# A perceiver block on one core: 64-row context transposes around the scores, weighted sums side by side, gate logits by four products

## The diff under test

In the pair loop each context transpose of 128 rows becomes two of 64 rows (one for each half of the array), in two blocks with a semaphore (`t_crossed`) between them. The two halves are put around other work: low part 0 between the two blocks of the odd item's weights, low part 1 behind the odd scores, high part 0 ahead of the last scores and high part 1 behind them. Each block starts with `apart`, a nop. Both `weigh` calls stand side by side behind low part 1. In the expert stage the gate's high and low weights lie in one tile `WG`, so the product with the high activations makes both columns at once (16 wide), and VectorE adds the two halves with a reduction.

```diff
-                    def transpose_low(n, k, loads):
-                        pe.wait_ge(ctx_in[k], loads)
-                        reach(pe, t_lo, n * 2)
+                    def transpose_low(n, k, loads, h):
+                        if h == 0:
+                            pe.wait_ge(ctx_in[k], loads)
+                            reach(pe, t_lo, n * 2)
+                        else:
+                            pe.wait_ge(t_crossed, n * 2 + 1)
+                        apart(pe)
                         for x in range(2):
                             for t in range(KT):
-                                o = (x * KT + t) * P
-                                last = nc.tensor.transpose(psT[:, o:o + P], CXl[k][:, x, t, :], ident[:])
-                        last.then_inc(t_done, 1)
+                                o = (x * KT + t) * P + 64 * h
+                                last = nc.tensor.transpose(psT[:, o:o + 64], CXl[k][ROWS[h], x, t, :], ident[ROWS[h], ROWS[h]])
+                        last.then_inc(t_done if h else t_crossed, 1)
-                    def transpose_high(n, k):
-
-                        pe.wait_ge(t_lo, n * 2 + 1)
+                    def transpose_high(n, k, h):
+
+                        if h == 0:
+                            pe.wait_ge(t_lo, n * 2 + 1)
+                        else:
+                            pe.wait_ge(t_crossed, n * 2 + 2)
+                        apart(pe)
                         for t in range(KT):
-                            last = nc.tensor.transpose(psT[:, t * P:t * P + P], CXh[k][:, t].rearrange("p x c -> p (x c)"), ident[:])
-                        last.then_inc(t_done, 1)
+                            o = t * P + 64 * h
+                            last = nc.tensor.transpose(psT[:, o:o + 64], CXh[k][ROWS[h], t].rearrange("p x c -> p (x c)"), ident[ROWS[h], ROWS[h]])
+                        last.then_inc(t_done if h else t_crossed, 1)
...
                             transpose_weights(a - 1, 1, 0)
+                        if before(p, NP - 2):
+                            transpose_low(p + 2, j, i * LOADS + 2 * LOADS, 0)
+                        if after(p, 0):
+                            transpose_weights(a - 1, 1, 1)
+                        scores(a + 1, 1, p, j, 0)
+                        if before(p, NP - 2):
+                            transpose_low(p + 2, j, i * LOADS + 2 * LOADS, 1)
+                        if after(p, 0):
                             if j == 1:
                                 reach(pe, fin_step, i * 3)
                             weigh(0, 1 - j, 0 if j else 2)
-                            transpose_weights(a - 1, 1, 1)
-                        scores(a + 1, 1, p, j, 0)
-                        if before(p, NP - 2):
-                            transpose_low(p + 2, j, i * LOADS + 2 * LOADS)
-                        if after(p, 0):
                             pe.wait_ge(pt_act, p * 2)
                             pe.wait_ge(pt_dve, p * 2)
                             weigh(1, 1 - j, 1 if j else 3)
...
                             values(p + 1, 1 - j, 0)
+                        if before(p, NP - 2):
+                            transpose_high(p + 2, j, 0)
                         scores(a + 1, 1, p, j, 1)
+                        if before(p, NP - 2):
+                            transpose_high(p + 2, j, 1)
                         if j == 0 and after(i, 0):
                             finish(i - 1, p * 2 + 4)
-                        if before(p, NP - 2):
-                            transpose_high(p + 2, j)
                         if more:
                             values(p + 1, 1 - j, 1)
...
-                            nc.vector.tensor_tensor(lg[:], psG[:, 0:E], gate_b[:], ALU.add).then_inc(F["lg_read"], 1)
+                            nc.vector.tensor_reduce(lgs[:], psG[:, 0:2 * E].rearrange("p (w e) -> p e w", w=2), AX.X, ALU.add).then_inc(F["lg_read"], 1)
                             wait(dve, "lg_read", s + 1)
+                            nc.vector.tensor_tensor(lg[:], lgs[:], gate_b[:], ALU.add).then_inc(F["lg_ready"], 1)
+                            wait(dve, "lg_ready", s + 1)
...
-                            split_mm(psG[:, 0:E], [((gh[:, c], gl[:, c]), (WGh[:, c], WGl[:, c])) for c in range(DC)]).then_inc(F["lg_done"], 1)
+                            for c in range(DC):
+                                nc.tensor.matmul(psG[:, 0:2 * E], gh[:, c], WG[:, c], start=c == 0, stop=False, skip_group_check=True)
+                                last = nc.tensor.matmul(psG[:, 0:E], gl[:, c], WG[:, c, 0:E], start=False, stop=c == DC - 1, skip_group_check=True)
+                            last.then_inc(F["lg_done"], 1)
```

More of the change, by code:

```diff
@@ L404, in perceiver_kernel @@
                      "pt_dve", "pv_done", "recip_done", "rst_ready", "pst_ready", "rt_done", "fin_step",
-                     "w2_in", "w2_hi", "wo_in", "wo_hi", "pads", "k_crossed", "v_crossed", "pt_crossed", "m_copied")
+                     "w2_in", "w2_hi", "wo_in", "wo_hi", "pads", "k_crossed", "v_crossed", "pt_crossed", "m_copied", "t_crossed")
             (t_done, t_hi, t_lo, k_done, k_hi, k_lo, q_ready, key_ready, v_done, v_evac, s_done, clipped,
              m_free, exp_done, pl_copied, pt_done, pt_act, pt_dve, pv_done, recip_done, rst_ready, pst_ready,
-             rt_done, fin_step, w2_in, w2_hi, wo_in, wo_hi, pads, k_crossed, v_crossed, pt_crossed, m_copied) = (sem(n, cross) for n in names)
+             rt_done, fin_step, w2_in, w2_hi, wo_in, wo_hi, pads, k_crossed, v_crossed, pt_crossed, m_copied, t_crossed) = (sem(n, cross) for n in names)
             psK, psP, psS, psO, psM = (pb[:, 0, :], pb[:, 1, :]), (pb[:, 2, :], pb[:, 3, :]), (pb[:, 4, :], pb[:, 5, :]), pb[:, 6, :], (pb[:, 0, 0:DC * P], pb[:, 1, 0:DC * P])
@@ L838, in _ @@
                     pe.wait_ge(pads, 1)
-                    transpose_low(0, 0, LOADS)
-                    transpose_high(0, 0)
+                    for h in range(2):
+                        transpose_low(0, 0, LOADS, h)
+                    for h in range(2):
+                        transpose_high(0, 0, h)
                     keys(0, 0, 0)
                     keys(0, 0, 1)
-                    transpose_low(1, 1, LOADS)
+                    for h in range(2):
+                        transpose_low(1, 1, LOADS, h)
                     values(0, 0, 0)
                     values(0, 0, 1)
-                    transpose_high(1, 1)
+                    for h in range(2):
+                        transpose_high(1, 1, h)
                     def step(i, j, p):
@@ L909, in perceiver_kernel @@
         WSh, WSl = sb("WSh", [P, DC, D], f32r), sb("WSl", [P, DC, D], f32r)
-        WGh, WGl = sb("WGh", [P, DC, E], f32r), sb("WGl", [P, DC, E], f32r)
+        WG = sb("WG", [P, DC, 2 * E], f32r)
         decay = sb("decay", [P, T])
@@ L941, in perceiver_kernel @@
                  "j_done", "x2_ready", "st_ready", "mv_ready", "ve_ready", "rs_ready", "xn_ready", "kt_done", "g_hi",
-                 "g_lo", "lg_done", "l_done", "lg_read", "gneg_ready", "gexp_done", "th_done", "half_ready",
+                 "g_lo", "lg_done", "l_done", "lg_read", "lg_ready", "gneg_ready", "gexp_done", "th_done", "half_ready",
                  "hid_ready", "grec_ready", "gprob_ready", "top_ready", "idx_ready", "idf_ready", "hot0_ready", "hot_ready",
@@ L1174, in step @@
                             act.wait_ge(wg_in, 16)
-                            nc.scalar.activation(WGh[:], wg_raw[:], ACT.Copy).then_inc(s_g_hi, 1)
+                            nc.scalar.activation(WG[:, :, 0:E], wg_raw[:], ACT.Copy).then_inc(s_g_hi, 1)
                         if last:
@@ L1256, in step @@
                             dve.wait_ge(s_g_hi, 2)
-                            nc.vector.tensor_tensor(WGl[:], wg_raw[:], WGh[:].bitcast(f32), ALU.subtract)
+                            nc.vector.tensor_tensor(WG[:, :, E:2 * E], wg_raw[:], WG[:, :, 0:E].bitcast(f32), ALU.subtract)
                             dve.wait_ge(dist_step, 5)
@@ L1397, in perceiver_kernel @@
             HTl = [sf(f"HTl{k}", [P, 2, DC, P], f32r) for k in range(2)]
-            lg, gexp, gprob, top8, hot0, hot = (sf(n, [P, E]) for n in ("lg", "gexp", "gprob", "top8", "hot0", "hot"))
+            lg, lgs, gexp, gprob, top8, hot0, hot = (sf(n, [P, E]) for n in ("lg", "lgs", "gexp", "gprob", "top8", "hot0", "hot"))
             gneg, gsum, grec, idf = sf("gneg", [P, 1]), sf("gsum", [P, 1]), sf("grec", [P, 1]), sf("idf", [P, E])
```

## What the kernel has to compute

```
x = x + xattn(layernorm(x), ctx)        # k, v = ctx @ Wk + bk, ctx @ Wv + bv; softmax over 257 keys
x = x + attn(layernorm(x))              # causal, T = 32
logits = fx @ w_gate + gate_bias        # fx: 2048 x 256, w_gate: 256 x 8
probs  = softmax(logits); top 2 of 8
out = x + swiglu(fx @ w_shared_in) @ w_shared_out + sum_e w[e] * (swiglu(fx @ w1) @ w2[e])
```

## Where the time went without the edit

| what | value |
|---|---|
| time, median of 3 runs | 700.62 us (698.43 to 700.99) |
| the profiled execution: its own time, its span | 706.08 us, 703.7 us |
| busy share of the span: PE, PEld, DVE, ACT, POOL | 93%, 75%, 71%, 60%, 43% |
| 200 to 300 us: PE, PEld, DVE, ACT, POOL busy | 98.07, 82.03, 71.20, 78.45, 46.31 us |
| 200 to 300 us: granted clock of TensorE | 1.00 |
| 600 to 650 us: PE, DVE busy | 49.36, 42.44 us of 50 |
| chain that ended last | DVE 12%, PE 8%, issue 6%, POOL 5% |

### Profiler output for the unedited kernel

How to read it: one execution, slowest core, us unless ns; L and a number is a source line. 1 busy time by engine, 2 the same in 40 slices (tenths; PEclk the granted TensorE clock), 3 DMA queues, 4 the chain that set the end, 5 groups by cost and what they waited for, 6 DMA issues and landing times. The chain is left out here.

```text
span 703.7 us, 25709 instructions
## 1 busy us (share of the span) xinstructions
PE 651.3 (93%) x9018; PEld 528.2 (75%) x9018; DVE 499.1 (71%) x1531; ACT 424.8 (60%) x1152; POOL 302.7 (43%) x550
## 2 busy tenths in 40 slices
PE   2979999999999999999998589978999999999996
PEld 2858888888888888888887478867777777777774
DVE  5736767767677677677676487556888888888873
ACT  3527777877787887788787266532444544454422
POOL 5113555443545433544433424122446544554433
PEclk9979999999999999999999699986999999999999
DMA  7062221211211211211200000000000000000000
GB/s 212 1 180 52 50 53 30 52 45 30 52 47 35 52 37 37 52 37 45 52 7 2 16 1 0 2 1 1 9 9 15 8 7 7 15 7 7 7 16 15
DMA packets 46561, 23.04 MB, mean 33 GB/s; under 512 B 20865, under 2 KB 46017, under 8 KB 46529
## 3 DMA queue, kind: packets, MB, share of 16 engines
q1 hardware_dynamic: 46464, 22.62, 11.9%
q0 software_dynamic: 64, 0.00, 0.1%
HBM read 20.51 MB, written 2.10 MB: 32 GB/s over the span
## 5 line engine op out<-in xcount | busy, mean ns | idle before, releaser
L572 ACT ACTIVATE PR<-SC,neg_max 128x257 f32<-128x257 f32 x256 | 127.3, 504 | 0.0
L631 DVE TENSOR_SCALAR_CACHE_REDUCE SC<-pb 128x257 f32<-128x257 f32 x256 | 97.9, 420 | 25.0 <-PE pb L796 25.0
L487 POOL COPY PL<-PR 128x4 f32<-128x4 f32 x64 | 12.3, 193 | 169.2 <-ACT PR L572 169.2
L796 PE MATMUL pb<-KR,QB 64*128 64x258 f32 x768 | 73.3, 294 | 0.3 <-DVE SC L631 0.3
L637 DVE COPY PTs<-pb 128x512 f32<-128x512 f32 x64 | 44.2, 691 | 41.0 <-PE pb L810 40.8
L810 PE MATMUL pb<-ident,PR 64*128 64x64 f32 x1024 | 57.9, 230 | 5.8 <-ACT PTs L579 1.4
L618 DVE TENSOR_TENSOR TR<-pb,TR 128x512 fp32r<-128x512 f32 x64 | 35.7, 557 | 35.1 <-ACT TR L542 34.9
L810 PEld LDWEIGHTS pb<-ident,PR 64*128 64x128 f32 x1024 | 45.3, 139 | 17.0 <-issue 14.2
L1493 ACT ACTIVATE weighted<-pb,gw 128x256 f32<-128x256 f32 x64 | 26.8, 473 | 50.9 <-PE pb L920 50.9
L796 PEld LDWEIGHTS pb<-KR,QB 64*128 64x128 f32 x768 | 55.7, 188 | 0.9 <-issue 0.8
L622 DVE SCALAR_TENSOR_TENSOR KR<-pb,bk,KR 128x512 fp32r<-128x512 f32 x64 | 47.7, 747 | 11.4 <-ACT KR L554 11.4
(11 more groups left out here) (246 smaller groups left out, 1854.8 us busy)
## 6 DMA issues: line engine op xcount, KB each, us to landing
CXl<-in_ctx_dram SPq DMA_DIRECT2D x64, 128.0 KB, 2.5
CXh<-in_ctx_dram SPq DMA_DIRECT2D x64, 64.0 KB, 2.4
X<-in_x_dram SPq DMA_DIRECT2D x4, 512.0 KB, 8.5
OT<-in_L_ffn_w_dram SPq DMA_DIRECT2D x16, 128.0 KB, 2.1
out_dram<-X SPq DMA_DIRECT2D x16, 128.0 KB, 1.7
QT<-n_L_ffn_w_shared_in_dram SPq DMA_DIRECT2D x1, 512.0 KB, 7.0
QT<-in_L_ffn_w_shared_dram SPq DMA_DIRECT2D x1, 512.0 KB, 7.4
wqraw<-in_L_xattn_Wq_dram SPq DMA_DIRECT2D x1, 256.0 KB, 3.7
```

The source lines that it names most:

```text
L572: nc.scalar.activation(PR[k][:, g, :], SC[k][:, g, :], ACT.Exp, bias=neg_max[k][:, g:g + 1], scale=-1.0, accum_out=sums[par][:, g, k:k + 1 ...
L631: nc.vector.tensor_scalar(SC[k][:, g, :], psS[r][:, 0:S], -CLAMP, CLAMP, ALU.max, ALU.min, accum_out=neg_max[k][:, g:g + 1]).then_inc(clip ...
L796: last = nc.tensor.matmul(psS[h][:, 0:SP_], q, KR[k][ROWS[h], c, kb, x, :], start=m == 0, stop=m == 2)
```

## On the chip

The edit saved 1.2% of the run time.

| | before | after |
|---|---|---|
| time, median | 700.16 us (698.43 to 700.99) | 691.69 us (689.9 to 692.69) |
| ratio, 95% interval | | 0.9878 (0.9846 to 0.991) |
| profiled execution: its own time, its span | 706.08, 703.7 us | 689.9, 688.1 us |
| PE, DVE, ACT busy from 200 to 300 us | 98.07, 71.20, 78.45 us | 99.11, 73.51, 81.43 us |
| two pairs of the loop, from 270 to 340 us | 21.35 us | 20.63 us |

The kernel is 8.5 us faster. The two profiled spans differ by more, 15.6 us, because the profiled execution of before was a long one (706.08 us) and ran part of its stretch behind the loop at a lower clock: from 400 to 420 us the granted clock was 0.83, after the change 1.00. So the loop's period is compared, at clock 1.00 in both, from one block of low context transposes to the same block two pairs on. Two pairs are 0.72 us shorter; over 30 pairs that is 10.8 us.

The account below looks back on a forecast made before the run. The prediction took TensorE to bound the pair loop. About 0.17 us a pair, 5 us over 30 pairs, plus 3 us from the finishing wait and 1 us from the gate made 9 us saved: 691 us, range 678 to 705.

Parts of the forecast that it names:

- Fewer changes of tile shape: In the pair loop on TensorE, an odd pair changes shape two times instead of seven: 5 x 0.13 = 0.65 us less.
- Half-tiles cost what whole ones did: In the pair loop, twelve half-tiles cost as much as six whole tiles if one row group takes one every 0.06 us.
- The rival: Half-tiles of one row group take 0.12 us each, the pair is 0.55 us longer, about 713 us; slower overall had chance 0.15.
- The nops: Each new block of half-tiles begins with a nop of 0.12 us; four more add 0.48 us; if hidden behind matmuls, 677 us.
- The finishing wait: Finishing products in the pair loop waited 2.9 us for residual keys; the high transposes' second half fills that, saving 3 us.
- The gate: In the expert stage, two products of 0.11 us fewer on 16 tiles, 3.5 us; VectorE's added reduction leaves 1 us gained.

## Review

### Why the prediction came close, and which step failed

The time was forecast at 691 us and measured at 691.69 us. That the loop would gain from fewer changes of tile shape came true, but one step of the sum was wrong and others were off in size. The misses nearly cancelled: the loop gave 10.8 us where 8 had been forecast, the gate lost 1 us where 1 us of gain had been forecast. So the close figure is in part luck.

**Main cause.** TensorE is busy 98 to 99% of the pair loop. In a pair without finishing products it changed its tile shape seven times before and changes it twice now, at about 0.13 us a change; besides, a wait of 0.24 us in every second pair is gone. So the loop runs two pairs in 20.63 us instead of 21.35, 10.8 us over 30 pairs. The expert stage loses about 1 us of that; the medians differ by 8.5 us, with an interval of 6.3 to 10.8 us. With the gate put back as it was, two pairs still take 20.63 us. The gain needs both parts of the loop's change: with whole transposes, but both sums side by side, two pairs take 21.16 us (696.54 us in all); with half-tiles, but the even sum between the blocks of weights, 21.72 us (707.54 us).

**Fewer changes of tile shape: right in kind, counted a little high.** The prediction priced a change at 0.13 us and counted five fewer in a pair, 0.65 us. Two sums of 32 products took 0.58 and 0.59 us with a change behind each; 64 in a row, with one change and nothing to wait for, took 1.03 us: 0.14 us for the change. With the 0.44 us by which the other blocks became shorter, the changes gave about 0.58 us. The Trainium skill, TensorEngine Tiling (Array Packing), Key Properties, says that changing the tiling mode drains TensorE; the trace agrees in most places, with 0.09 to 0.14 us, but behind the second chunk of the odd scores no cost shows (0.45 us with a change, 0.46 without), and why stays open. In a pair with finishing products, which have a tile shape of their own, only four changes went, eight before and four after.

**Half-tiles cost what whole ones did: right.** Two high half-tiles of one row group took 0.10 us up to the scores, 0.05 us each; 0.06 us had been forecast. The rival, in which a half-tile takes as long as a whole one (0.12 us each, 713 us), did not happen.

**The nops: the step that failed.** The prediction read the issue time in front of earlier blocks, 0.12 us each, as the price of their nop and charged 0.48 us per pair for four more. With a second nop in each of the four blocks two pairs stayed at 20.63 us: a further nop costs nothing. In its place stand two losses. The sums side by side take 1.25 us instead of 1.03, because VectorE's copy of the odd weights comes late: 0.22 us; moved ahead, that copy let them take 1.03 to 1.10 us. And the low transposes, split into two blocks, take 0.67 us where the forecast has 0.61 (four times 0.12 us, and 0.13 us for the change of shape that stays behind them): 0.06 us, which comes from the first block, 0.34 us for four half-tiles counted at 0.24, behind which the second block of weights waits for the first. Together that is 0.28 us against the 0.48 charged to the nops. With 0.58 us saved, about 0.3 us of a pair remains (9.76 us instead of 10.05); over both kinds of pair it is 0.24 us, the finishing wait left out, where 0.17 us had been forecast.

**The finishing wait: right size, wrong cause.** 0.24 us in every second pair did go (counted between blocks of low transposes, a pair with finishing products fell from 11.30 to 10.82 us, one without only from 10.05 to 9.82; counted between the weights' transposes, as in the ledger, the latter is 9.76). But the second half of the high transposes does not fill it: with the finishing products ahead of that half the period stayed at 20.63 us. With whole transposes behind the finishing products the wait was gone as well. What fits all of these is the distance: from the start of the last low transposes to the finishing products it was 2.77 us before, the wait included, and is 3.15 us now, 3.04 us with the finishing products moved ahead and 2.88 us with whole transposes, as both sums stand in between, so VectorE has more time for the residual keys. This reading was not tested by itself: with the even sum back in its old place the wait was gone too, with 3.08 us, where a wait of the odd sum lengthens the way.

**The gate: 1 us forecast, nothing came.** A tile of the expert stage took 14.06 us before and with the old gate in the new loop, 14.12 us with the new one, so the 0.22 us saved on TensorE (two products of 0.11 us) is gone and 16 tiles lose 0.06 us each, about 1 us. Timeline of DVE and of POOL, one tile of the changed kernel:
```profile
584.20 0.17 DVE L1591 TENSOR_REDUCE lgs<-pb 128x8 f32<-128x16 f32 x1
584.39 1.07 DVE L1593 TENSOR_TENSOR lg<-lgs,gate_b 128x8 f32<-128x8 f32 x1
585.50 0.16 DVE L1595 TENSOR_REDUCE gneg<-lg 128x1 f32<-128x8 f32 x1
585.58 0.71 DVE L1033 STREAM_TRANSPOSE probT<-prob 128x512 f32<-128x512 f32 x1
```
```profile
584.39 1.05 POOL L1026 TENSOR_TENSOR prob<-expo,prec 128x512 f32<-128x512 f32 x1
```
By the trace, what sets the period there is the path over GpSimd's probabilities and their transposition on VectorE; TensorE now waits about 0.3 us a tile for them. Of the 0.06 us, no run shows the cause by itself: the new addition takes 1.07 us in about every second tile, but the tiles in between do not come back to 14.06 us either (14.08 us from 485.40 to 499.48).

### What to carry over

On an engine that is busy 98% of a loop, count blocks from start to start and the changes of tile shape between them; grouping blocks of one shape pays less when the operand of the later one is not ready by then. Idle time put down to issue in front of a block need not be the price of the instruction that stands there: double the instruction and see. When one engine's order is changed to shorten a wait, look at what its next results are waited for: an earlier copy gave back 0.15 us and cost 0.54 us.

### What was not expected of the hardware

The addition of the gate's bias, 128 x 8 elements, took 0.16 us when one input came from PSUM, beside an addition of GpSimd. With both inputs in SBUF it took 0.83 to 1.07 us in about every second tile, when a multiplication of GpSimd (1.05 us) had started at the same moment or up to 0.23 us before, and it ended with that one; it took 0.17 us in the tiles between, where it had started 0.01 to 0.03 us ahead. A reduction of VectorE with one SBUF input took 0.16 us in the middle of the same multiplication. Timeline of DVE and POOL, before, then after:
```profile
585.80 0.16 DVE L1573 TENSOR_TENSOR lg<-pb,gate_b 128x8 f32<-128x8 f32 x1
...
585.32 0.74 POOL L1458 TENSOR_TENSOR X<-X,pair 128x256 f32 x1 [0.33 <-POOL pair L1453]
```
```profile
598.54 0.17 DVE L1593 TENSOR_TENSOR lg<-lgs,gate_b 128x8 f32<-128x8 f32 x1
598.74 0.16 DVE L1595 TENSOR_REDUCE gneg<-lg 128x1 f32<-128x8 f32 x1
...
598.55 1.08 POOL L1026 TENSOR_TENSOR prob<-expo,prec 128x512 f32<-128x512 f32 x1
```
The Trainium skill, GPSIMD Engine Reference, Specifications, states that GpSimd's SBUF interfaces are shared with VectorE, in contention with instructions of VectorE that have two SBUF inputs; the trace agrees, with 1.07 against 0.17 us.

Half of the low transposes put between two blocks of which the second waits for the first cost nothing: 0.61 us from block to block with and without them.
